# Convolutions, transpositions and Toeplitz casts of the next tile: from blocks three to seven to blocks five to nine

### What is the reference?

```python
# 1: a long convolution along the 512 values, masked to each sequence's length
kernel = _get_kernel(log_dt, C, log_A_real, A_imag, Lq)      # (32, 512), one row per channel
y = irfft(rfft(u_m, n=2*Lq) * rfft(kernel, n=2*Lq))[..., :Lq] + u_m * D[:, None]
x = x + y * mask
# 2: a gated feed-forward step, 512 -> 1376 -> 512, with low-rank adapters chosen per sequence
gate = x @ W_gate.T + adapter;  up = x @ W_up.T + adapter
act = silu(gate) * up
x = x + act @ W_down.T + adapter
```

### What was edited?

One number changes: the five entries of `ssm_at` have the keys 5 to 9 in place of 3 to 7. PE, ACT and DVE all read this table, and the list that assigns the ring banks reads it too (L438), so the order of the bank uses changes with it. What the steps do, their number and the waits written in them are the same; SP's and POOL's programs don't change, though some of their waits are for T and D.

```diff
-        self.ssm_at = {3 + k: [("Q", k)] * (stacked and k < ht) + [(s, k - 1) for s in ("CDY" if stacked else "CD") if k > 0] +
+        self.ssm_at = {5 + k: [("Q", k)] * (stacked and k < ht) + [(s, k - 1) for s in ("CDY" if stacked else "CD") if k > 0] +
                        [(s, k) for s in "UT" if k < ht] for k in range(ht + 1)}
```

### What does the profiler show before the change?

The page is one execution under the profiler, slowest core; times in us unless marked ns, Lnnn a source line. Parts: engine busy times, 40 slices in busy tenths (PEclk is TensorE's granted clock), DMA queues, the critical chain, the costliest instruction groups (busy, mean ns, idle before and its releaser), DMA issues.

```text
span 1037.7 us, 14210 instructions
## 1 busy us (share of the span) xinstructions
PE 1010.6 (97%) x4613; PEld 831.2 (80%) x4613; DVE 660.9 (64%) x1169; ACT 408.8 (39%) x597; POOL 67.2 (6%) x103
## 2 busy tenths in 40 slices
PE   5799999999999999999999999999999999999997
PEld 4787888788887888878887888878888788878886
DVE  6774695747946497556957479464975559664333
ACT  4565333643235422453336432354224532353321
POOL 8211000000000000000000000001000000000000
PEclk9999999999999999999999999999999999999999
DMA  8452100131001310032100310013100220000001
GB/s 218 112 162 77 22 20 1 42 82 35 4 0 58 74 30 0 0 76 65 20 0 35 87 32 7 0 55 76 30 0 0 73 68 20 0 27 14 1 1 43
DMA packets 85618, 43.33 MB, mean 42 GB/s; under 512 B 69180, under 2 KB 76152, under 8 KB 83672
## 3 DMA queue, kind: packets, MB, share of 16 engines
q1 hardware_dynamic: 85592, 43.01, 15.9%
HBM read 34.50 MB, written 8.47 MB: 41 GB/s over the span
## 4 chain that ended last, share of the span: by engine, by line
PE 83%; DVE 7%; ACT 5%; issue 2%; POOL 2%; DMA 1%; ACTq 0%; DVEq 0%; POOLq 0%
PE ring L1614 16%; PE ring L1612 16%; PE ring L1613 16%; PE ring L1684 7%; PE down L1613 7%; PE down L1614 7%; PE down L1612 7%; PE td L1614 2%; PE td L1613 2%; PE td L1612 2%; ACT low_hi L984 1%; ACT low_hi L976 1%; DVE xT L1292 1%; DVE low_f L1337 1%; ACT low_lo L977 1%
## 5 line engine op out<-in xcount | busy, mean ns | idle before, releaser
L1612 PE MATMUL ring<-xT_hi,wgs_hi 128*128 128x512 f32 x704 | 275.7, 392 | 0.7 <-DVE silu L1420 0.7
L1614 PE MATMUL ring<-xT_hi,wgs_lo 128*128 128x512 f32 x704 | 276.3, 393 | 0.0
L1613 PE MATMUL ring<-xT_lo,wgs_hi 128*128 128x512 f32 x704 | 275.1, 391 | 0.0
L1001 ACT CAST act_hi<-silu 128x512 fp32r<-128x512 f32 (+1 forms) x88 | 54.5, 620 | 324.9 <-DVE silu L1420 324.8
L1420 DVE TENSOR_TENSOR silu<-silu,ring 128x512 f32<-128x512 f32 (+1 forms) x88 | 60.2, 684 | 181.4 <-PE ring L1684 180.4
L1612 PEld LDWEIGHTS ring<-xT_hi,wgs_hi 128*128 128x128 f32 x704 | 132.3, 188 | 29.5 <-DVE silu L1420 1.3
L1613 PEld LDWEIGHTS ring<-xT_lo,wgs_hi 128*128 128x128 f32 x704 | 132.2, 188 | 28.3
L1614 PEld LDWEIGHTS ring<-xT_hi,wgs_lo 128*128 128x128 f32 x704 | 132.2, 188 | 27.8
L1292 DVE STREAM_TRANSPOSE xT<-x_mid 32x128 f32<-32x128 f32 x448 | 135.6, 303 | 6.7
L1613 PE MATMUL down<-wds_lo,act_hi 128*128 128x512 f32 (+1 forms) x352 | 137.4, 390 | 0.0
L1614 PE MATMUL down<-wds_hi,act_lo 128*128 128x512 f32 (+1 forms) x352 | 137.4, 390 | 0.0
(11 more groups left out here) (207 smaller groups left out, 1188.1 us busy)
## 6 DMA issues: line engine op xcount, KB each, us to landing
tl<-kernel_rows SPq DMA_DIRECT2D x32, 256.0 KB, 3.3
x_quads<-in_x SPq DMA_DIRECT2D x448, 16.0 KB, 1.7
x_mid<-in_x SPq DMA_DIRECT2D x7, 1024.0 KB, 7.0
out_x<-resid SPq DMA_DIRECT2D x7, 1024.0 KB, 4.0
stage<-in_L_cond_W_gate SPq DMA_DIRECT2D x10, 256.0 KB, 4.5
stage<-in_L_cond_W_up SPq DMA_DIRECT2D x10, 256.0 KB, 4.7
stage<-in_L_cond_W_down SPq DMA_DIRECT2D x10, 256.0 KB, 5.0
resid<-in_x SPq DMA_DIRECT2D x1, 1024.0 KB, 7.9
```

Source lines behind the costliest of these rows:

```text
L1001: act.copy(self.act_hi[0:rows, fc % 2, :], self.silu[0:rows, :]).then_inc(sem("act_hi"), 1)
L1612: pe.matmul(out, lh, rh, start=start, stop=False)
L1613: pe.matmul(out, lh, rl, start=False, stop=False)
L1614: return pe.matmul(out, ll, rh, start=False, stop=stop)
```

### How long did it take before?

| what | value |
|---|---|
| median of 3 runs | 1041.47 us (1041.14 to 1041.58) |
| the profiled execution | 1039.4 us, of which the span of the trace is 1037.7 us |
| granted TensorE clock over the span | 0.998 |
| busy share PE, PEld, DVE, ACT, POOL | 97%, 80%, 64%, 39%, 6% |
| chain that ended last, by engine | PE 83%, DVE 7%, ACT 5%, the rest 5% |

### Did it help?

The kernel now needs 1.3% more time.

The changed kernel takes 1054.88 us (median of 4 runs, 1052.76 to 1057.07) where the kernel before took 1041.53 us: a ratio of 1.0128, 95% interval 1.0103 to 1.0152, or 13.4 us more (10.7 to 15.8). In a second series it took 1056.15 us against 1041.37 us, 1.0146 (1.0127 to 1.0165). The profiled execution took 1053.56 us with a span of 1051.8 us, 14.1 us more than the span before.

What follows compares the result with a forecast made beforehand. PE was taken as the bound, busy 1010.6 of 1037.7 us; 7 tiles x 1.97 = 13.8 us lost, less 0.2, gave +13.6 us and a median of 1055.1 us, own range 1052 to 1057.5, wider range 1051.5 to 1060.5.

Steps and rivals of the forecast that it cites:

- The bound and the place: PE bounds, DVE is full in blocks with C; PE would wait for `act_lo` ahead of `down_lora(10)`, about 2 us.
- DVE's last stretch carried over: DVE's times after the last C, taken from block 8 to block 10: `act_lo` ends at 11.68 us, 2.05 later.
- The price of a tile: At `down_lora(10)` PE loses 1.97 us in each of 7 tiles, neither made up nor added to behind it.
- The rest of the sum: Over the whole kernel: 13.8 minus 0.2 gives +13.6 us; profile 1053.0 us, median 2.07 us above it, 1055.1.
- The term for the waits that go in the first tile: Blocks 3 to 7, where DVE gets lighter: PE's short waits for DVE go, winning 0.2 us.
- the step from the profile to the median: Profiled execution lies 2.07 us under the median; the same was added to 1053.0 us to give 1055.1 us.
- The clock rival: After each new wait in the loop the clock falls to half, costing 11.2 us more: 1066 us; chance 0.04.
- The collision rival: POOL's masks collide with DVE's additions to x in each tile: 1059 to 1064 us; chance 0.06.
- Not slower: Gated of block 10 early enough, DVE ahead, no PE wait: 1041.3 us; chance 0.07, including too little to tell.

Runs made afterwards that it cites:

- the run that moved both pieces: Changed kernel with the next tile's block-1 `wgs_lo` work moved behind the second half of `xT_lo`, and the first half of `xT_lo` behind `act_lo`: 1045.62 us, 1.0040.
- the half transposes in the kernel before: Kernel before with 8 in place of 16 transposes in Y of channel 3: 1041.34 us, 0.9997.
- the one with both halves of `xT_lo` first: Kernel before with both halves of `xT_lo` ahead of `act_lo` in block 10, not only the first: 1051.39 us, 1.0094.

### Why was the prediction right, and where it was off?

- *The bound and the place.* PE at the bound, DVE full in the blocks with C, and the loss at `down_lora(10)` for want of `act_lo`: borne out by the waits after, and by the kernels that moved or left out DVE's work alone. One reading was too simple: of the 0.99 us that DVE is idle from one C to the next, its wait for `act_hi` is 0.69 us; the rest is small gaps between its instructions.
- *DVE's last stretch carried over.* From the first product of block 10 (421.50) gated ends at 9.96 us (forecast 9.94), `act_lo` at 11.70 (11.68), the weight load starts at 11.75 (11.74), the second matmul at 12.09 (12.05). Rows of a block could be carried over because the same engine does the same list in a queue without gaps.
- *The price of a tile.* 1.94 to 1.98 us by the length of the tiles two to seven, where 1.97 was forecast. Behind the wait nothing was made up or added.
- *The rest of the sum.* Off, by errors that nearly cancelled. The term for the waits that go in the first tile was put at 0.2 us and measured 0.6 (the list of waits has only 0.16 us of it as idle time of PE); so the seven tiles grew by 13.2 us and not 13.6. The span grew by 14.1 all the same, since `lora_in` ahead of the first tile came 0.80 us later, in a part that the change doesn't touch; over all the profiles with a mean clock of 0.997 or 0.998 that start lies between 67.81 and 69.48 us, so 0.80 us is within its spread. And the step from the profile to the median was put as a constant 2.07 us, but was 1.3 us after in the first series. So it is in part luck that the forecast of 1055.1 us is within 0.3 us of that series; it is 1.1 us under the second. That step depends on how many of the runs have a lower mean clock, which the forecast left out; where the clock falls in such runs of the changed kernel is not shown.
- *The clock rival.* It did not come: the granted clock over the loop is 1.00, with the new waits in it. The Trainium skill's page "TensorE: Matmul & The Clock Gate", section "What's actually happening", has the lower level where PE is not active enough; the trace agrees in the preparation (0.03 us of PE's work in 3.00 us, then a clock of 0.50), and in the loop the seven waits of up to 1.7 us between full stretches did not bring it about.
- *The collision rival.* It did not come: after, the additions behind C take 0.69 us in every tile, also in the first, where one took 1.31 us before.
- *Not slower.* Ruled out, and the run with the keys 4 to 8 shows from which place on it would have been right: one light block between the last C and block 10 is enough.

### What carries over to other kernels?

When work of an engine that is off the bound is moved, look at what stands behind it in that engine's queue and how much light work follows before the bound engine needs something: VectorE, idle for over a third of the span, made PE late here because its idle time lay in other blocks. A step that starts right behind the end of what it reads (here 0.06 us) may have no room left, even where the list of waits shows no wait; delaying what it reads, as one of the runs did, shows whether that is so. And count a wait from start to start of the matmuls around it; the idle time in the list is less than what it costs.

### What did the runs show that was not expected?

The times of a kernel lie apart by its mean granted clock, and the profiles show the lower clock in the preparation. In the last series the kernel before took 1039.7 us (median of 8 runs) where the mean granted clock was 0.997 or 0.998, and 1042.0 us (21 runs) where it was lower, mostly 0.990 to 0.992. The three profiles with a lower mean clock (of the run that moved both pieces, of the half transposes in the kernel before, and of the one with both halves of `xT_lo` first) have one or two stretches of 13.7 us at half clock, all in the first 51 us; the earlier trace rows show a short one. In the stretch of 13.7 us shown above PE was busy for 11.04 us; why the clock stayed low in it is open. PE is not always busy in the preparation, and by the two medians the long half clock costs some 2 us. A profile with the short stretch beside a median that is mostly of executions with a long one differs by about that much, whatever the change does. In the changed kernel the times with a high and with a low mean clock lie some 3 us apart (1052.76 to 1053.69 and 1055.67 to 1057.07 us). Why more than before was not settled, since no profile of it has the low mean clock; that the new waits add something there is not ruled out.
